# A gated cross-attention kernel: projections issued one step ahead, and query projections as three products of high and low parts

## The edit

Stage A runs for batch s+1 in step s instead of for batch s, except that batch 0 and the transposes of batch 1 stay ahead of step 1; step 1 holds the projections of batch 1 and the whole of stage A of batch 2, and step 7 holds no stage A. Within a step the context is transposed in slot 2, keys are projected in slot 4, the input is transposed in slot 5, queries are projected in slot 7, and their low part follows in slot 1 of the next step; values move from slot 7 to slot 1. The queries become three float32r products, for which `wq_lo` is made once, and VectorE makes a low part `xt_lo` of every transposed input. The order in which the PSUM banks are used changes. GpSimd fills the stacks head by head, the third stack within step 1. Keys go ahead of queries in the prologue and on the DMA queue.

```diff
+LAG = {"A": -1, "B": 1, "C": 2, "D": 3, "E": 4}
-        lag = STAGES.index(stage)
+        lag = LAG[stage]
-            [("c_t", "A", ct_lo_done, 1, 1), ("k", "A", k_lo_done, 2, 2), ("v", "B", v_done, 1, 1)],
-            [("max1", "C", max_t_copied, 2, 2), ("x_t", "A", x_t_copied, 1, 1), ("q", "A", q_lo_done, 2, 2),
-             ("max0", "B", max_t_copied, 2, 1), ("x2_t", "E", state_ready, 2, 2)],
+            [("max1", "C", max_t_copied, 2, 2), ("v", "B", v_done, 1, 1), ("c_t", "A", ct_lo_done, 1, 1),
+             ("k", "A", k_lo_done, 2, 2), ("x2_t", "E", state_ready, 2, 2)],
+            [("max0", "B", max_t_copied, 2, 1), ("x_t", "A", xt_lo_done, 1, 1), ("q", "A", q_lo_done, 2, 2)],
...
-            def fill_second():
-                nc.gpsimd.memset(q_st[1][:, :, :].bitcast(FP32), 0.0).then_inc(q_zeroed[1], 1)
-                nc.gpsimd.memset(k_st[1][:, :, :].bitcast(FP32), 1.0).then_inc(k_ones[1], 1)
+            def fill_stacks(u):
+                for tile, value, done in ((q_st[u], 0.0, q_zeroed[u]), (k_st[u], 1.0, k_ones[u])):
+                    for h in range(HC):
+                        nc.gpsimd.memset(tile[:, h, :].bitcast(FP32), value).then_inc(done, 1)
+            def fill_values():
...
                 if st.base == 1:
+                    input_scale(At(2))
+                    normalize_input(At(2))
                     low_second(0, o_n, q_hi, q_lo, q_lo_done)
                     low_second(1, x_b, k_hi, k_lo, k_lo_done)
+                    fill_stacks(2)
...
             input_scale(At(0))
+            pool.wait_ge(xn_done, 1)
+            fill_stacks(1)
             input_scale(At(1))
             normalize_input(At(1))
-            fill_second()
+            fill_values()
...
             def project_q(st, a, blocks=range(C)):
-                pe.wait_ge(x_t_copied, a.count(1, 1))
+                pe.wait_ge(xt_lo_done, a.count(1, 1))
                 psum = free_bank(pe, st, "q") if blocks[0] == 0 else projected(a, "q", 1)
-                project(psum, times_q(x_t), q_ready, blocks)
+                project(psum, times_q((xt_hi, xt_lo)), q_ready, blocks)
...
+                    if j == 7 and a:
+                        project_q(st, a)
+                    if st.base == 1:
+                        if j == 1:
+                            project_q(Step(0), At(1))
+                        if j == 2:
+                            project_k(Step(0), At(1))
+                        if j == 3:
+                            project_v(st, b, 0)
+                            project_v(st, b, 1)
+                        if j == 4:
+                            transpose_context(st, a)
+                            transpose_max(st, b, 0, "max0")
+                        if j == 5:
+                            transpose_x(st, a)
+                        if j == 6:
+                            project_k(st, a)
...
+            def query_weight_lo():
+                low_part(flat(wq_lo), weight_bank[1][:, :], flat(wq_hi), wq_copied, 1, wq_copied)
+
+            def split_input(a):
+                low_part(flat(xt_lo), misc[bank_of("x_t")][:, :], flat(xt_hi), x_t_copied, a.count(1, 1), xt_lo_done)
```

More of the change, by code:

```diff
@@ L124, in build @@
         wkv_hi, wkv_lo = (sb(f"wkv_{part}", [P, 2, C, D], F32R) for part in ("hi", "lo"))
-        wq_t = sb("wq_t", [P, C, D])
+        wq_hi, wq_lo = (sb(f"wq_{part}", [P, C, D], F32R) for part in ("hi", "lo"))
         wo_hi, wo_lo = (sb(f"wo_{part}", [P, C, D], F32R) for part in ("hi", "lo"))
@@ L154, in build @@
         xn = sb("xn", [P, TC, D])
-        x_t = sb("x_t", [P, C, S])
+        xt_hi, xt_lo = (sb(f"xt_{part}", [P, C, S], F32R) for part in ("hi", "lo"))
         stats = sb("stats", [P, TC, 6])
@@ L205, in build @@
         prod = sb("prod", [P, PAIRS, 2, TC])
-        gr_alpha2 = sb("gr_alpha2", [P, PAIRS, 2, TC])
-        coef_0, coef_1, coef_c, coef = (sb(f"coef_{i}", [P, PAIRS, 3, 2, TC]) for i in ("0", "1", "c", "sum"))
+        gr_alpha2 = prod
+        coef_0, coef_1, coef = (sb(f"coef_{i}", [P, PAIRS, 3, 2, TC]) for i in ("0", "1", "sum"))
         gh1 = sb("gh1", [P, B])
@@ L274, in free_bank @@
                 at = Step(st.base + (i - back) // len(order)).batch(stage)
+                if at is not None and at.base == 1 and name in "qk":
+                    pe.wait_ge(full_done["qk".index(name)], C)
+                    break
                 if at is not None:
@@ L335, in stack_queries @@
                     if at.base < RING:
-                        sp.wait_ge(q_zeroed[at.ring], 1)
+                        sp.wait_ge(q_zeroed[at.ring], HC if at.ring else 1)
                     else:
@@ L342, in stack_queries @@
                 for o in blocks:
-                    stack_part(at, q_st, 0, q_hi, o)
-                    stack_part(at, q_st, 2, q_hi, o)
+                    if at.base > 0 or o > 0:
+                        stack_part(at, q_st, 0, q_hi, o)
+                        stack_part(at, q_st, 2, q_hi, o)
                 sp.wait_ge(q_lo_done, at.count(2, 1 + blocks[-1]))
@@ L351, in stack_keys @@
                 if at.base < RING:
-                    sp.wait_ge(k_ones[at.ring], 1)
+                    sp.wait_ge(k_ones[at.ring], HC if at.ring else 1)
                 sp.wait_ge(k_hi_done, at.count(2, 1 + blocks[-1]))
                 for o in blocks:
-                    if at.base > 0 or o > 0:
-                        stack_part(at, k_st, 0, k_hi, o)
-                        stack_part(at, k_st, 1, k_hi, o)
+                    stack_part(at, k_st, 0, k_hi, o)
+                    stack_part(at, k_st, 1, k_hi, o)
                 sp.wait_ge(k_lo_done, at.count(2, 1 + blocks[-1]))
@@ L390, in _ @@
             for o in range(C):
+                stack_keys(At(0), (o,))
                 stack_queries(At(0), (o,))
-                stack_keys(At(0), (o,))
             def step(st):
-                a, b, c = st.batch("A"), st.batch("B"), st.batch("C")
-                a = a if st.base >= 2 else None
+                b, c = st.batch("B"), st.batch("C")
+                n = At(st.base) if 2 <= st.base < B else None
                 if c:
@@ L405, in step @@
                     load(At(3))
[L406 to L410, removed]
+                if n:
+                    if n.base + 2 < B:
+                        load(At(n.base + 2))
+                    stack_keys(n, range(C))
+                    stack_queries(n, range(C))
                 if b and st.base > 1:
@@ L552, in step @@
                 if st.base == 1:
+                    input_scale(At(2))
+                    normalize_input(At(2))
                     low_second(0, o_n, q_hi, q_lo, q_lo_done)
                     low_second(1, x_b, k_hi, k_lo, k_lo_done)
-                if st.base + 1 < B:
-                    n = At(st.base + 1)
+                    fill_stacks(2)
+                if st.base + 2 < B:
+                    n = At(st.base + 2)
                     input_scale(n)
@@ L562, in step @@
                 if st.base == 1:
-                    fill_third()
+                    fill_others()
                     load_gates()
@@ L599, in transpose_weight @@
                 if i == 3:
-                    pe.wait_ge(wq_copied, 1)
+                    pe.wait_ge(wq_copied, 2)
                 for ci in range(C):
@@ L623, in times_kv, with times_parts @@
                         ((src[0], wkv_hi), (src[0], wkv_lo), (src[1], wkv_hi)) for ci in range(C)]
+            def times_parts(src, hi, lo):
+                return [(s_part[:, ci, :], w_part[:, ci, :]) for s_part, w_part in
+                        ((src[0], hi), (src[0], lo), (src[1], hi)) for ci in range(C)]
             def times_q(src):
-                return [(src[:, ci, :], wq_t[:, ci, :]) for ci in range(C)]
+                return times_parts(src, wq_hi, wq_lo)
             def times_o(src):
-                return [(s_part[:, ci, :], w_part[:, ci, :]) for s_part, w_part in
-                        ((src[0], wo_hi), (src[0], wo_lo), (src[1], wo_hi)) for ci in range(C)]
+                return times_parts(src, wo_hi, wo_lo)
             def project(psum, pairs, ready, blocks):
@@ L732, in transpose_max @@
                 if use == "max0" and at.base == B - 1:
-                    pe.wait_ge(v_done, B - 1)
+                    pe.wait_ge(v_done, B)
                     psum = max_bank(at, use)
@@ L756, in products @@
                     pe.wait_ge(w1_split, 8)
-                    pe.wait_ge(max_t_copied, 2 * (B - 2) + 2)
+                    pe.wait_ge(q_lo_done, 2 * B)
+                    pe.wait_ge(max_t_copied, 2 * (B - 2) + 1)
                 elif n < TP:
@@ L801, in layer3 @@
                 pe.wait_ge(g2_done, n + 1)
+                if n == 0:
+                    pe.wait_ge(state_ready, 2 * (B - 1))
                 if n >= 1:
@@ L865, in transpose_state @@
                 if e.base == B - 4:
-                    pe.wait_ge(uv_done, TP)
+                    pe.wait_ge(max_t_copied, 2 * (B - 1) + 1)
```

(143 more changed lines are left out.)

24 lines of the change are left out of this document (6 added, 18 removed).

## What the kernel has to compute

```python
def _L0_xattn_ref(query, key, value, Wq, bq, Wk, bk, Wv, bv, Wo, bo):
    q = proj(query, Wq, bq)          # y = x @ W.T + b, split in 16 heads
    k = proj(key, Wk, bk)
    v = proj(value, Wv, bv)
    scores = jnp.einsum('bhqd,bhkd->bhqk', q, k) / jnp.sqrt(jnp.float32(D_K))
    p_attn = jax.nn.softmax(scores, axis=-1)
    x = jnp.einsum('bhqk,bhkd->bhqd', p_attn, v)
    return x.transpose(0, 2, 1, 3).reshape(B, S, HEADS * D_K) @ Wo.T + bo

x = x + jnp.tanh(g_xattn[0]) * _L0_xattn_ref(_layernorm(x), ctx_1024, ctx_1024, ...)
x = x + jnp.tanh(g_ffn[0]) * _L0_ffn_ref(_layernorm(x), ...)   # 3 cycles: out += coupling(out) * twist(out)
```

## The kernel as it stood

| what | value |
|---|---|
| median of 3 runs | 267.17 us (266.41 to 269.35) |
| the profiled execution | 267.34 us, its span 265.5 us |
| TensorE busy | 241.5 us (91%) |
| VectorE busy | 195.3 us (74%) |
| ScalarE busy | 168.7 us (64%) |
| GpSimd busy | 125.2 us (47%) |
| chain that ended last | TensorE 77%, VectorE 11%, ScalarE 4% |
| TensorE's first score product of steps 1, 2, 3 and 5 | at 15.84, 28.22, 50.49 and 90.24 us |

### Its profile

The page is one execution under the profiler, slowest core; times in us unless marked ns, Lnnn a source line. Parts: engine busy times, 40 slices in busy tenths (PEclk is TensorE's granted clock), DMA queues, the critical chain, the costliest instruction groups (busy, mean ns, idle before and its releaser), DMA issues.

```text
span 265.5 us, 5723 instructions
## 1 busy us (share of the span) xinstructions
PE 241.5 (91%) x1970; PEld 171.1 (64%) x1970; DVE 195.3 (74%) x478; ACT 168.7 (64%) x362; POOL 125.2 (47%) x166
## 2 busy tenths in 40 slices
PE   7787598999899999999899989999999898999970
PEld 6665365777678777677678657756675666565640
DVE  5589969689889889889869886641411429998885
ACT  2453458567667767767667767587676555656765
POOL 5497959213344253353330240095093599992002
PEclk9999779999999999999999999999999999999996
DMA  5853534524224224205204200000000000000045
GB/s 159 284 192 127 195 102 159 175 85 159 83 86 163 80 84 155 88 7 175 67 7 159 84 2 5 0 6 0 2 0 0 0 2 1 1 0 4 0 139 178
DMA packets 24727, 21.37 MB, mean 80 GB/s; under 512 B 3851, under 2 KB 24667, under 8 KB 24699
## 3 DMA queue, kind: packets, MB, share of 16 engines
q1 hardware_dynamic: 23162, 19.95, 22.5%
q10 hardware_dynamic: 1008, 0.92, 1.0%
q0 software_dynamic: 528, 0.14, 0.4%
HBM read 5.97 MB, written 2.10 MB: 30 GB/s over the span
## 4 chain that ended last, share of the span: by engine, by line
PE 77%; DVE 11%; ACT 4%; issue 3%; DMA 1%; ACTq 1%; POOL 1%; DVEq 1%; POOLq 0%
PE bank L617 18%; PE bank L719 11%; PE bank L652 10%; PE bank L767 9%; PE bank L796 8%; PE bank L611 6%; DVE neg_max L1326 5%; PE bank L660 5%; PE bank L787 4%; PE bank L805 3%; PE bank L745 2%; DMA x<-in_L_xattn_Wq_dram 1%; DVE max_parts L1337 1%; DVE x L1510 1%; PE bank L817 1%
## 5 line engine op out<-in xcount | busy, mean ns | idle before, releaser
L1326 DVE TENSOR_REDUCE neg_max<-bank 128x2 f32<-128x512 f32 x128 | 81.8, 683 | 13.5 <-PE bank L652 13.2
L1132 ACT ACTIVATE probs<-bank 128x512 f32<-128x512 f32 x128 | 69.8, 599 | 22.0 <-PE bank L660 21.5
L652 PE MATMUL bank<-k_st,q_st 63*128 63x256 f32 x256 | 47.6, 315 | 4.8 <-DVE neg_max L1326 2.4
L660 PE MATMUL bank<-q_st,k_st 64*128 64x256 f32 x256 | 47.5, 316 | 0.0
L652 PEld LDWEIGHTS bank<-k_st,q_st 63*128 63x128 f32 x256 | 34.1, 189 | 18.4 <-issue 10.7
L490 POOL TENSOR_TENSOR var_eps<-mean_var_all,eps 128x2 f32<-128x2 f32 x8 | 1.6, 202 | 82.6 <-DVE mean_var_all L1367 82.6
L660 PEld LDWEIGHTS bank<-q_st,k_st 64*128 64x128 f32 x256 | 33.6, 189 | 2.3 <-issue 2.0
L719 PE MATMUL bank<-probs,v_sl 128*32 128x256 f32 x512 | 34.6, 388 | 0.0
L796 PE MATMUL bank<-v_sl,w_sb 128*128 128x512 f32 x48 | 23.6, 614 | 0.5 <-ACT v_sl L1038 0.5
L536 POOL TENSOR_SCALAR xr<-x,mean_var_all,rstd_all 128x256 f32<-128x256 f32 x16 | 22.3, 1401 | 0.0
L719 PEld LDWEIGHTS bank<-probs,v_sl 128*32 128x32 f32 x512 | 13.4, 110 | 10.4 <-ACT probs L1132 0.6
(11 more groups left out here) (205 smaller groups left out, 522.8 us busy)
## 6 DMA issues: line engine op xcount, KB each, us to landing
q_st<-q_hi SPq DMA_DIRECT2D x32, 128.0 KB, 2.1
k_st<-k_hi SPq DMA_DIRECT2D x30, 128.0 KB, 2.1
x_in<-in_x_dram SPq DMA_DIRECT2D x8, 256.0 KB, 2.7
c_in<-in_ctx_dram SPq DMA_DIRECT2D x8, 256.0 KB, 3.2
q_st<-q_lo SPq DMA_DIRECT2D x16, 128.0 KB, 2.1
k_st<-k_lo SPq DMA_DIRECT2D x16, 128.0 KB, 2.1
out_dram<-x SPq DMA_DIRECT2D x4, 256.0 KB, 2.2
out_dram<-x SPq DMA_DIRECT2D x7, 128.0 KB, 1.8
```

The source lines that it names most:

```text
L652: return nc.tensor.matmul(psum[:, t * S:(t + 1) * S], q_st[b.ring][rows, j, t * P:(t + 1) * P], k_st[b.ring][rows, j, :], start=True, stop ...
L660: return nc.tensor.matmul(st_bank[e][:, i * S:(i + 1) * S], k_st[c.ring][rows, 2 * g + i, t * P:(t + 1) * P], q_st[c.ring][rows, 2 * g + i ...
L1132: nc.scalar.activation(probs[:, j % 4, 2 * e_row:2 * e_row + 2, :].rearrange("p i s -> p (i s)"), st_bank[e_row][:, :], ACT.Exp, scale=DK ...
L1326: nc.vector.tensor_reduce(neg_max[:, j // 4, i, j % 4, :], max_psum(b, j, i)[:, :].rearrange("p (t s) -> p t s", t=TC), AX.X, ALU.max, neg ...
```

## Forecast, written ahead of the run

TensorE was taken to bound the steady steps, VectorE close behind, and VectorE's maxima step 1. Terms -0.8 - 3.4 + 4 + 0.4 - 4.5 gave about -4.3 us, rounded further for vanishing stack waits: 262.5 us, between 257.5 and 267.

## Timing with the edit

The kernel now needs 5.0% more time.

The changed kernel takes 280.14 us (278.26 to 283.24) against 266.41 us (265.36 to 269.35) for the kernel before beside it: a ratio of 1.0496, 95% interval 1.0437 to 1.0554. It is slower by 13.7 us at the medians. The profiled execution took 278.26 us, its span 276.3 us against 265.5 us.

A forecast was written before the change was run, and what follows sets the result against it.

The forecast's parts named there:

- the term for step 1: Step 1 (12.4 us before) takes up stage A of batch 2; both engines then have about 15 us: 4 us more.
- Step 2, "4.5 us less": Step 2 (22.3 us): most of the loss from VectorE's held cast and TensorE's lowered clock should go, 4.5 us less.
- Stage A a step earlier, "3.4 us less" in step 7: Step 7 loses two transposes and two projections, some 4.7 us of TensorE work, and becomes VectorE-bound: 3.4 us less.
- The three query products, "0.8 us gained over steps 3 to 6": Steps 3 to 6: TensorE freed about 0.35 us a step, VectorE gains a 0.68 us low part; 0.8 us gained.
- The way to end slower: Small fills hold VectorE's cast in step 1, clock falls, VectorE bounds steady steps: about 269 us; 0.12 for slower by over 1%.
- the forecast had 0.4 more: Prologue, before step 1: two more low parts ahead of the first query product, 0.4 us more.

## Looking back

### Why the prediction was wrong

The main cause of the slowdown is a load that was left where it was while its reader moved. The change takes the layer-norm statistics of batch n+2 in step n instead of those of batch n+1, but the input of batch 3 is still issued at the end of step 1, behind the copies into the stacks. VectorE stood 5.36 us ahead of batch 3's statistics and 2.00 us ahead of batch 4's. The low part of batch 2's input and the row maxima stood behind them, TensorE had nothing to do, and its granted clock fell to 0.58 from 34 to 40 us. With the loads of x issued a step earlier, and nothing else changed, the kernel took 269.5 us instead of 280.1: the ratio to the kernel before falls from 1.050 to 1.010. With the statistics put back a step and the loads left alone it took 269.7 us. The kernel before with the statistics alone moved ahead took 270.9 us instead of 266.6. The late load is not all of the miss: without it the kernel still took 7.0 us more than the forecast of 262.5 us, and lay above its range, which ended at 267 us.

The Trainium skill, on its page "TensorE: Matmul & The Clock Gate", in the section "Architectural detail: the array is 16× 32×32, not 1× 128×128", calls the queues of VectorE and ScalarE strict first-in, first-out. The trace of the changed kernel agrees: a subtraction of 0.66 us on VectorE, the low part of batch 2's input, needed nothing of the load of batch 3 and yet started only after the statistics of batch 3, for which VectorE had stood idle for 5.36 us.

Point by point:

- **The step that failed** is the term for step 1, the step that takes up stage A of batch 2: "both engines then have about 15 us to do, so 4 us more". It counted the work of the engines and put the wait for what they read at nothing. Step 1 took 10.9 us more (23.3 instead of 12.4). Without the late load it took 16.6 us, 4.2 more, so the work itself was sized rightly.
- **Step 2, "4.5 us less"**, counted on a cast no longer held by GpSimd's fills and on a clock that stays up. The step came out 1.0 us longer, as the second wait and the lower clock fell into it; with early loads it was 2.4 us shorter (19.8 instead of 22.2). The mechanism fits: the cast that had lasted 2.80 us beside GpSimd's fills took 0.17 us where no fill ran beside it, and with early loads the clock stayed at 1.00. The size was too large by about 2 us. The Trainium skill's page "SBUF — State Buffer", section "SBUF: two separate sides", says that a GpSimd operation and certain VectorE operations (those in a mode with two ports, among others) lock a shared pair of ports against each other for the whole instruction. The trace before fits that in part: the cast started within one fill, and it ended at 30.91 us with the next one (30.88). No run here had the cast meet the new, smaller fills, so they are not shown to help.
- **Stage A a step earlier, "3.4 us less" in step 7**: step 7 fell from 19.6 to 16.7 us, 2.9 less, and the first score product of step 8 then waited 0.79 us for VectorE's maxima. This term held, a little too large. What follows the start of step 8 grew by 1.9 us, for which the sum had no term; where that lies was not worked out.
- **The three query products, "0.8 us gained over steps 3 to 6"**: the products did fall from 1.99 to 1.58 us a batch, but these four steps took 80.4 us instead of 80.3, and with early loads 80.3. With early loads and one float32 product in place of the three they took 80.8. So the three products gained about 0.4 us over the four steps, half of what was forecast, and the rest of the change lost as much. The whole kernel says the same only at a like granted clock: with early loads, three products took 267.9 and 268.2 us where the clock was 0.990 or 0.991, and one product 268.2 to 268.6 us. The medians, 269.5 and 268.5, stand the other way round, as the lower clock came in six of eight executions of the one and in two of ten of the other.
- **The way to end slower** was named as VectorE's 16-column cast being held by the small fills, with the clock falling again. It did not happen: no such cast took more than 0.28 us. VectorE was indeed held and the clock did fall, but by a load, and the steady steps did not become longer.

What keeps the steady steps from gaining is seen in the chain of waits from 53 to 130 us, as shares of that stretch. In the kernel before it holds no VectorE operation at all:

```profile
by line: PE bank L617 34.1%; PE bank L719 19.5%; PE bank L652 19.5%; PE bank L611 10.7%; PE bank L660 8.4%; PE bank L745 4.3%; issue 2.8%; PE bank L735 1.7%
```

With the change and early loads, VectorE's maxima, normalization and statistics are in it:

```profile
by line: PE bank L636 29.3%; PE bank L674 19.0%; PE bank L741 14.3%; DVE neg_max L1366 10.1%; PE bank L630 6.9%; PE bank L682 4.6%; PE bank L767 4.6%; issue 2.6%; DVE o_n L1425 1.7%; PE bank L757 1.5%; DVEq L1390 1.3%; DVE stats L1387 1.3%;
```

With early loads and one float32 product, without the low part of the input on VectorE, they are in it nearly as much:

```profile
by line: PE bank L636 30.6%; PE bank L674 17.6%; PE bank L741 15.6%; DVE neg_max L1360 8.9%; PE bank L630 6.4%; PE bank L682 5.9%; PE bank L767 4.6%; issue 1.8%; DVE o_n L1419 1.7%; PE bank L757 1.5%; DVEq L1384 1.3%; DVE stats L1381 1.3%;
```

So most of VectorE's part in the chain is not the low part's doing; it came with the rest of the change, such as the new order of the work. Which piece of it is to blame was not tried.

What the remaining 1% over the kernel before is made of was read from traces only, from the first score product of each step. With early loads the time up to step 1 is 0.4 us less (the forecast had 0.4 more; step 1 started between 15.5 and 16.2 us in the profiled kernels), step 1 takes 4.2 more, step 2 2.4 less, steps 3 to 6 0.1 more, step 7 2.9 less, and what follows 1.8 more; together that is the 0.4 us by which those two spans differ. The profiled execution with early loads was the fastest of its kernel (267.9 us of a median of 269.5, at a granted clock of 0.991, where six of the eight had 0.983 to 0.985). One execution at the lower clock can be seen in a trace, of the kernel with early loads and one product (270.5 us, clock 0.984): there the granted clock was 0.82 from 175 to 180 us, against 1.00 in the profiled execution with early loads and three products, and what follows the start of step 8 took 118.9 us instead of 117.1. So the 1.5 us between the fastest and the usual execution may well lie behind step 8 too, but this is not shown for the kernel itself.

### What to carry to other kernels

When a stage of a software pipeline is moved ahead, list every reader that moves with it, and for each the transfer that feeds it and that transfer's place in its queue; a sum of engine work does not show one that arrives too late. A list of waits names the last releaser: where that is a short operation that itself had nothing to wait for, look at what stands ahead of it in its engine's order. When work is moved between engines, follow the chain of waits in the steady steps too: an engine that was off it before (VectorE here, busy for 14.00 of 15 us) can enter it. And where two medians differ by less than the executions of one kernel do, compare executions at a like granted clock before reading a cost from them.

### What the runs showed of the hardware that was not expected

- A hole costs more than its length. In the changed kernel, after TensorE had been idle from about 29.9 to 35.96 us, twelve products took 2.8 us instead of the 1.6 of the same products in a steady step (granted clock 0.58 over 34 to 40 us against 1.00), and they stood on the path.
- Two loads of 256 KB by the same queue took different times to land: 3.08 us from the issue in step 1, and 4.67 us in step 2. DMA was busier in the first case (0.73 of its time from 31 to 34 us) than in the second (0.57 from 42.03 to 46.7 us). In step 2 four copies into the stacks were issued behind the load before it landed; whether they held it up was not tried.
- In the kernel before with the statistics ahead, one idle stretch of VectorE of 4.3 us gave TensorE a wait of 5.73 us and made step 1 6.2 us longer, but the kernel as a whole lost 4.3 us. Step 2 took 1.4 us less there, with the cast at its start at 0.17 us instead of 2.80.
